# A new order of the first batch's weight splits and loads, with the sums of squares of q and k on GpSimd

### Which function is being tuned?

```python
x = x + xattn(layernorm(x), ctx)
x = x + ffn(layernorm(x))

# xattn, INNER = 16 * 128
q = rms_norm(x @ q_w + q_b, nq_s)
k_txt = rms_norm(ctx[:, 257:] @ k_w + k_b, nkt_s);   v_txt = ctx[:, 257:] @ v_w + v_b
k_img = rms_norm(ctx[:, :257] @ ki_w + ki_b, nki_s); v_img = ctx[:, :257] @ vi_w + vi_b
out = (sdpa(q, k_txt, v_txt) + sdpa(q, k_img, v_img)) @ o_w + o_b
# rms_norm: x * rsqrt(mean(x * x over INNER) + 1e-6) * scale

# ffn: act_quant to 8 bits, weight_quant to -1, 0, 1
h = silu(bitlinear(x, w1)) * bitlinear(x, w3)
y = bitlinear(h, w2)
```

### Which lines change?

The raw loads of the last chunks are issued ahead of a store that stood before them. Splits and scales of chunks stand at other k tiles; the products for the fourth group of the last image key and the last bias row are worked in slots of `core`, on another bank, and the rows of the first two value groups are put in at fixed slots. In the first batch the running sums of squares of q and k are added by GpSimd, after its cast of the same tile, in place of VectorE.

```diff
--- before.py
+++ after.py
@@ -516,10 +516,17 @@
             return gram_bank(k)[:, n * P:(n + 1) * P]
 
         L_ORDER = [3, 2, 0, 1]
-        l_bank = bank[7][0:NB, :]
+        L_BANKS = [bank[7][0:NB, :]] * 3 + [bank[4][0:NB, :]]
         ROW_BANKS = [bank[4], bank[4], bank[3], bank[2]]
         spread_bank = bank[3]
         ROW_SLOT, SPREAD_SLOT = 1, 6
+        KEYS_SLOT = 3
+
+        def row_slot(b, c):
+
+            if b == 0 and c < 2:
+                return 7 + 3 * c
+            return [s for s in range(N_SLOTS) if ("v", c, NT - 1) in ended_in(s)][0]
 
         FFN_AHEAD = 3
         STATS_SLOT, XN_SLOT, XHIGH_SLOT, XLOW_SLOT = 68, 70, 73, 74
@@ -626,23 +633,22 @@
                 load_raw(WV, 0)
                 store_split(10)
                 store_split(11)
+                load_raw(WVI, 0)
                 store_split(12)
-                load_raw(WVI, 0)
                 store_split(13)
+                load_raw(WO, 2)
                 store_split(14)
-                load_raw(WO, 2)
+                load_raw(WO, 3)
                 store_split(15)
-                load_raw(WO, 3)
+                load_raw(WV, 1)
                 store_split(16)
-                load_raw(WV, 1)
+                load_raw(WVI, 1)
                 store_split(17)
-                load_raw(WVI, 1)
                 store_split(18)
                 store_split(19)
                 sp.dma_start(xres[:, :, :], x_view[0]).then_inc(s_xres, 16)
                 for n in range(20, 24):
                     store_split(n)
-                load_row(0, 0)
                 for t in (4, 5, 6):
                     sp.wait_ge(s_wst[t], 16 * [e[2] for e in SPLITS].count(t))
 
@@ -757,9 +763,9 @@
                 for u in range(NU):
                     n = NU * b + u
                     weights(b, u)
-                    if u == 0:
-                        row(b, 0)
-                    if u == 1:
+                    if b == 0 and u == 1:
+                        load_row(0, 0)
+                    if u == (6 if b == 0 else 1):
                         row(b, 1)
                     if u == 7:
                         row(b, 2)
@@ -862,10 +868,19 @@
                 pool.wait_ge(s_qkt, n + 1)
                 pool.tensor_copy((qt, kt)[ph][:, 0, j, :], bufa[:, j % 4, :]).then_inc(s_qkh, 1)
 
+            def square_add(ph, j):
+
+                acc = (acc_q, acc_k)[ph]
+                pool.wait_ge(s_qks, 16 * ph + j + 1)
+                wait(pool, s_acc, sums(ph, j - 1))
+                pool.tensor_tensor(acc[:, :], acc[:, :], bufb[:, j % 4, :], ALU.add).then_inc(s_acc, 1)
+
             def head(b):
 
                 for j in range(H):
                     qk_high(b, 0, j)
+                    if b == 0 and j:
+                        square_add(0, j)
                     if b == 0 and j == 2:
                         context_max(b)
                     if j == 5 and b:
@@ -879,13 +894,15 @@
                         statistics(G_KI23)
                 for j in range(H):
                     qk_high(b, 1, j)
+                    if b == 0 and j:
+                        square_add(1, j)
                     if b == 0 and j == 0:
                         statistics(G_V3)
                     if b == 0 and j == 3:
                         statistics(G_V2)
                     if b == 0 and j == 7:
                         statistics(G_O01)
-                    if b == 0 and j == 10:
+                    if b == 0 and j == 11:
                         statistics(G_V0)
                     if b == 0 and j == 12:
                         statistics(G_O23)
@@ -1073,8 +1090,9 @@
                         split_high(WK, 2)
                         split_high(WKI, 2)
                         split_high(WV, 3)
+                    if b == 0 and j == 5:
                         split_high(WVI, 3)
-                    if b == 0 and j == 5:
+                    if b == 0 and j == 6:
                         split_high(WV, 2)
                     if b == 0 and j == 7:
                         split_high(WK, 3)
@@ -1086,10 +1104,9 @@
                     if b == 0 and j == 10:
                         last_keys(0)
                         split_high(WO, 1)
-                    if b == 0 and j == 12:
+                    if b == 0 and j == 13:
                         split_high(WV, 0)
                         split_high(WVI, 0)
-                    if b == 0 and j == 13:
                         last_keys(1)
                     if b == 0 and j == 14:
                         split_high(WO, 2)
@@ -1099,7 +1116,6 @@
                     split_high(WV, 1)
                     split_high(WVI, 1)
                     last_keys(2)
-                    last_keys(3)
 
             def last_keys(k):
 
@@ -1109,7 +1125,7 @@
                 if k == 0:
                     act.wait_ge(s_ssq, 1)
                 wait(act, s_vls, 16 * k)
-                act.activation(vrow, l_bank, ACT.Identity, scale=csv[0:NB, c:c + 1]).then_inc(s_vle, 1)
+                act.activation(vrow, L_BANKS[k], ACT.Identity, scale=csv[0:NB, c:c + 1]).then_inc(s_vle, 1)
                 act.wait_ge(s_vle, k + 1)
                 act.dma_start(v_last[:, c * 512:(c + 1) * 512], vrow).then_inc(s_vls, 16)
 
@@ -1157,8 +1173,11 @@
                     for job in ended_in(s):
                         if job[0] == "v":
                             v_high(b, job[1], job[2])
-                            if job[2] == NT - 1:
-                                row_high(b, job[1])
+                    for c in range(NC):
+                        if row_slot(b, c) == s:
+                            row_high(b, c)
+                    if b == 0 and s == KEYS_SLOT + 1:
+                        last_keys(3)
                     if s >= LAG_O and (s - LAG_O) % NT == 0:
                         h = (s - LAG_O) // NT
                         if h < H:
@@ -1482,7 +1501,7 @@
                 dst = (qt, kt)[ph]
                 dve.wait_ge(s_qkh, n + 1)
                 dve.tensor_tensor(dst[:, 1, j, :], bufa[:, i, :], dst[:, 0, j, :], ALU.subtract).then_inc(s_qkl, 1)
-                if j and not (n >= 12 and n < H):
+                if j and b:
                     square_add(b, ph, j)
 
             def square_add(b, ph, j):
@@ -1560,10 +1579,6 @@
                     if b == 0 and j == 13:
                         split_low(WK, 1)
                         split_low(WKI, 1)
-                        square_add(0, 0, 12)
-                        square_add(0, 0, 13)
-                    if b == 0 and j > 13:
-                        square_add(0, 0, j)
                 if b == 0:
                     gram_diagonals(G_V3)
                 for j in range(H):
@@ -1579,11 +1594,6 @@
                     if b == NB - 1 and j == 4:
                         layernorm_factors(0)
                 if b == 0:
-                    weight_scales(G_V1)
-                    key_row_scale(1)
-                    v_constants()
-                    v_scales(0)
-                    o_scales(0)
                     split_low(WV, 1)
                     split_low(WVI, 1)
 
@@ -1598,13 +1608,13 @@
                     split_low(WK, 2)
                     split_low(WKI, 2)
                     split_low(WV, 3)
-                    split_low(WVI, 3)
                 if j == 4:
                     weight_scales(G_V2)
                     key_row_scale(2)
                 if j == 5:
+                    split_low(WVI, 3)
+                if j == 6:
                     split_low(WV, 2)
-                if j == 6:
                     gram_diagonals(G_O01)
                 if j == 7:
                     split_low(WK, 3)
@@ -1613,24 +1623,29 @@
                     weight_scales(G_O01)
                     split_low(WVI, 2)
                 if j == 9:
-                    gram_diagonals(G_V0)
                     split_low(WO, 0)
                 if j == 10:
                     split_low(WO, 1)
                 if j == 11:
+                    gram_diagonals(G_V0)
+                if j == 12:
                     weight_scales(G_V0)
                     key_row_scale(0)
-                if j == 12:
                     gram_diagonals(G_O23)
+                if j == 13:
                     split_low(WV, 0)
                     split_low(WVI, 0)
-                if j == 13:
                     weight_scales(G_O23)
                     bias_row(0)
                 if j == 14:
                     gram_diagonals(G_V1)
                     split_low(WO, 2)
                 if j == 15:
+                    weight_scales(G_V1)
+                    key_row_scale(1)
+                    v_constants()
+                    v_scales(0)
+                    o_scales(0)
                     split_low(WO, 3)
                     bias_row(1)
 
@@ -1694,16 +1709,17 @@
                 kind, c, i = job
                 if kind == "v":
                     v_low(b, c, i)
-                    if i == NT - 1:
-                        row_low(b, c)
```

(21 more changed lines are left out.)

### What did one profiled run look like?

The page is one execution under the profiler, slowest core; times in us unless marked ns, Lnnn a source line. Parts: engine busy times, 40 slices in busy tenths (PEclk is TensorE's granted clock), DMA queues, the critical chain, the costliest instruction groups (busy, mean ns, idle before and its releaser), DMA issues.

```text
span 1249.5 us, 21417 instructions
## 1 busy us (share of the span) xinstructions
PE 1181.7 (95%) x6343; PEld 612.9 (49%) x6343; DVE 1080.6 (86%) x3049; ACT 877.0 (70%) x2000; POOL 464.6 (37%) x963
## 2 busy tenths in 40 slices
PE   4995989999999999999999999999999999999998
PEld 2473634434446844444458544444486444444443
DVE  6798969999978689999868799999596999977885
ACT  6987638777467767776487588773865887746774
POOL 1232204555224235554133255551241455542330
PEclk9997899999999999999999999999999999999999
DMA  9957938998886969998968598989865899786553
GB/s 348 394 203 276 363 139 211 200 205 177 173 280 175 281 168 233 187 200 150 280 191 264 183 199 195 213 154 220 277 188 213 218 196 194 157 260 163 106 113 97
DMA packets 404829, 263.84 MB, mean 211 GB/s; under 512 B 348229, under 2 KB 365253, under 8 KB 393450
## 3 DMA queue, kind: packets, MB, share of 16 engines
q1 hardware_dynamic: 404416, 262.36, 80.2%
q10 hardware_dynamic: 298, 0.11, 0.0%
HBM read 138.91 MB, written 36.86 MB: 141 GB/s over the span
## 4 chain that ended last, share of the span: by engine, by line
PE 54%; DVE 18%; issue 13%; ACT 8%; POOL 4%; DMA 3%; DVEq 0%; ACTq 0%; SPq 0%
PE psum L1895 15%; PE psum L1897 15%; PE psum L1896 15%; DVE ring L1733 5%; PE psum L2164 5%; ACT ring L1146 5%; POOL snmax L902 3%; PE psum L2174 3%; DVE ring L1717 3%; DVE ws L1352 1%; DMA pt<-ring 1%; DVE smax L1717 1%; DVE xres L1688 1%; DMA vt<-in_L_xattn_vi_w_dram 1%; ACT ws L971 1%
## 5 line engine op out<-in xcount | busy, mean ns | idle before, releaser
L1146 ACT ACTIVATE ring<-ring,snmax 128x257 f32<-128x257 f32 (+1 forms) x512 | 254.7, 499 | 123.1 <-POOL snmax L902 122.9
L1895 PE MATMUL psum<-xc,ws 128*128 128x255 f16 (+2 forms) x768 | 240.0, 312 | 15.8 <-ACT ring L1033 8.8
L1896 PE MATMUL psum<-xc,ws 128*128 128x255 f16 (+2 forms) x768 | 239.9, 312 | 0.0
L1897 PE MATMUL psum<-xc,ws 128*128 128x255 f16 (+2 forms) x768 | 239.6, 312 | 0.0
L1717 DVE CUSTOM_DVE_ANT_0 ring<-psum,rob,rq 128x257 f32<-128x257 f32 (+1 forms) x512 | 224.9, 477 | 0.0
L1733 DVE SCALAR_TENSOR_TENSOR ring<-ring,srp 128x257 f16<-128x257 f32 (+1 forms) x512 | 223.2, 480 | 0.8 <-ACT ring L1155 0.8
L902 POOL TENSOR_SCALAR snmax<-smax 128x2 f32<-128x2 f32 x256 | 85.5, 334 | 270.6 <-DVE smax L1717 270.6
L912 POOL TENSOR_SCALAR ring<-ring,srec 128x255 f16<-128x255 f32 x256 | 141.9, 554 | 25.3 <-DMA pt<-ring 1.2
L1155 ACT ACTIVATE ring<-ring,srp 128x257 f16<-128x257 f32 x256 | 127.7, 499 | 1.5 <-POOL srp L908 1.5
L863 POOL CAST kt<-ring 128x512 f16<-128x512 f32 x64 | 65.1, 1028 | 124.3 <-ACT ring L1023 124.3
L1895 PE MATMUL psum<-pt,vt 128*128 128x512 f16 x256 | 97.0, 379 | 8.5 <-DMA pt<-ring 7.4
(11 more groups left out here) (286 smaller groups left out, 2415.8 us busy)
## 6 DMA issues: line engine op xcount, KB each, us to landing
ws<-w_split SPq DMA_DIRECT2D x50, 1024.0 KB, 6.8
ws<-w_split SPq DMA_DIRECT2D x60, 512.0 KB, 5.4
w_split<-ws SPq DMA_DIRECT2D x16, 1024.0 KB, 5.4
vt<-in_L_ffn_w_dram SPq DMA_DIRECT2D x8, 704.0 KB, 9.1
w_split<-pt SPq DMA_DIRECT2D x5, 1024.0 KB, 5.9
ffn_t<-vt SPq DMA_DIRECT2D x3, 1408.0 KB, 11.3
qt<-in_L_xattn_q_w_dram SPq DMA_DIRECT2D x8, 512.0 KB, 9.6
vt<-in_ctx_dram SPq DMA_DIRECT2D x4, 1024.0 KB, 5.5
```

The source lines that it names most:

```text
L1146: e = act.activation(exps(n)[:, c0:c1], exps(n)[:, c0:c1], ACT.Exp, bias=snmax[:, n % 8, k:k + 1], accum_out=ssum[:, n % 8, k:k + 1])
L1895: pe.matmul(dst, lh, rh, start=first, stop=False)
L1896: pe.matmul(dst, lh, rl, start=False, stop=False)
L1897: return pe.matmul(dst, ll, rh, start=False, stop=last)
```

### How long did it take before?

| | before |
|---|---|
| time, median of 3 runs | 1248.6 us (1248.26 to 1249.47) |
| profiled execution | 1251.32 us, its span 1249.5 us |
| TensorE matmuls busy | 1181.7 us (95%) |
| VectorE busy | 1080.6 us (86%) |
| ScalarE busy | 877.0 us (70%) |
| GpSimd busy | 464.6 us (37%) |
| DMA | 263.84 MB, mean 211 GB/s |

### Did it help?

Run time went up by 8.2%.

The changed kernel takes 1350.44 us (median, 1350.16 to 1350.71), before 1248.26 us on the same chip: a ratio of 1.0817, 95% interval 1.0805 to 1.0828. It is 102 us slower, where 11 us less had been forecast. The span of the profiled execution is 1348.9 us. VectorE is busy for 1079.9 us (80% of the span), 0.7 us less than before, GpSimd for 510.2 us (38%), TensorE for 1197.6 us (89%).

A forecast was written before the change was run, and what follows sets the result against it. Before the first scores of the first batch TensorE was not the limit; long waits made most of its holes. Gains of 2 + 4 + 3 + 2 = 11 us, of 1248.6, gave 1237.5 us, range 1229 to 1245.

The forecast's parts named there:

- room for it: GpSimd, 5.38 and 7.69 us busy in stretches of 22 and 23 us, has room for adds estimated at 1.2 us each.
- The q tiles: Over q in the first batch TensorE runs without holes, so the sums there on GpSimd win nothing.
- The way to a slower end: GpSimd's adds near 2 us, in one order with casts, cost each of 16 k tiles 0.7 us: 1252 us; slower 0.07.
- VectorE's relief: First batch: 15 sums over k, 0.68 us each, leave VectorE; perhaps 2 to 3 us reach the end, 2 in the sum.
- The order: First batch, before the first scores: a later split, earlier raw loads and moved products shorten waits; 9 us.
- the last vi_w chunk: First-batch wait of 9.0 us, queued behind a store; raw loads issued one store earlier take some 3 to 5 us off.
- one of 8.8 us: First-batch wait for ScalarE's squares behind four chunk splits; moving one split two tiles later takes about 2 us off.
- the two products: Last product for the keys and a bias row, moved from hand-over into score slots; the idle 4 us there should go.

### Why was the prediction wrong?

The prediction was a gain of 11 us: shorter waits by the new order (9 us) and VectorE relieved of 15 sums over k (2 us). The kernel became 102 us slower.

**The main cause.** GpSimd's reductions over the partitions and its adds can't follow each other for free. At each change from one kind to the other GpSimd stands still for 5.7 to 10.5 us, and the change puts 20 such changes into the first batch, 142.0 us of idle time, in one line with the casts and reductions that VectorE waits for (114.8 us in the kernel after, 13.2 us before). Three of the changes, in the k tiles:

```profile
220.54 0.41 POOL L863 PARTITION_ALL_REDUCE astat<-stat  x1 [7.72 <-issue]
220.83 0.68 POOL L869 CAST kt<-ring 128x512 f16<-128x512 f32 x1
228.55 1.25 POOL L876 TENSOR_TENSOR acc_k<-acc_k,ring 128x512 f32<-128x512 f32 x1 [7.05 <-issue]
235.55 0.41 POOL L863 PARTITION_ALL_REDUCE astat<-stat  x1 [5.74 <-issue]
```

With the sums put back on VectorE and the new order kept, the kernel took 1246.99 us. With two plain copies in the place of each add, same waits and about the same work, 1248.86 us. With 30 adds of a single column that nothing needs, 1325.26 us: the changes alone, almost without work, cost 78 of the 103 us. With only the sums of k on GpSimd, and so 10 of the 20 changes, 1296.28 us, which is half of the loss.

At each change the trace has two instructions named MODIFY_POOL_CONFIG, 58 in the kernel after and 18 in the one before, and with copies in place of the adds 18 again. The Trainium skill, "GPSIMD Engine Reference", section 2.1 Instruction dispatch, says that GpSimd's kernels are loadable code and that the first call to a freshly loaded one pays about 6 us, without an instruction in the profile, counted from MODIFY_POOL_CONFIG. The traces agree as far as the shortest gaps go, 5.7 us; the mean here is 7.1 us and the longest 10.5 us, and a gap stands at each change, not at the first alone. That the gap is a load of code is argued from there and not shown, and no load is seen in the DMA traffic: the profile's two DMA queues for instructions moved 52 and 64 packets after, 52 and 63 before. What the runs show is that the gap stands at each change of kind, and that casts and copies make none.

**The step that failed.** The prediction priced an add on GpSimd by its length and asked only whether GpSimd had room for it. The length was right for an undisturbed add (1.2 us estimated, 1.25 us measured); in the mean it was 1.42 us over q and 1.81 us over k, single ones up to 3.37 us, and this is the small part of the miss. What stood around it was not looked at: the reductions between the tiles. The trace of the kernel before had the price: 18.3 us for three reductions behind the scores' multiplications, each with 6.1 us of idle and no releaser ahead of it. They stand at the end of a batch, where nothing else waits for GpSimd, and their code hints at why they are there: they reduce a constant into a tile that nothing reads, under a semaphore named "reductions_rehearsed".

**The q tiles.** The prediction said that TensorE runs without holes over q, so that the sums there win nothing, and put no loss on them. A stretch in which TensorE is busy for 41.01 of 42 us has, by estimate, only the slack of four banks, about 10 us of projections (12 matmuls of 0.216 us a tile). Two gaps of 7 us in a row are more than that. The sums of q made 54 of the 103 us (1350.44 less 1296.28).

**The way to a slower end.** The prediction had GpSimd's adds slowing each k tile by 0.7 us, to 1252 us. (Its own numbers give 1250.8 us: 16 times 0.7 is 11.2 us, less 9 us of the order, on 1248.6 us. The sum of its forecast, 1248.6 less 11, is 1237.6 and not 1237.5 us.) This exists: with real adds and no change of kind in the q and k tiles the kernel took 1258.76 us, 10 to 12 us over the sums on VectorE, and VectorE's subtractions took 1244 and 1053 ns in place of 735 and 686 ns. The Trainium skill, "GPSIMD Engine Reference", section 8 Key points, has the two engines share their interfaces to SBUF when VectorE reads two inputs there; the longer subtractions fit that. It is the smaller part of the loss. The changes with almost no work cost 78 us, the work without changes 10 to 12 us; 13 to 15 of the 103 us are in neither, and what makes them was not tried.

**VectorE's relief.** Forecast at 2 us. With the copies VectorE works none of the sums, and the kernel is not faster than with them (1248.86 against 1246.99 us). Beside the work on GpSimd the rest of VectorE's was slower: its subtractions took 954 and 883 ns beside the copies, 735 and 686 ns without them. What the relief is worth with nothing put on GpSimd instead was not measured.

**The order.** Forecast at 9 us, measured at 1.5 us (with the sums on VectorE, ratio 0.9988, 0.9979 to 0.9997). The waits fell as forecast, from 9.0 to 5.0 us for the last vi_w chunk and from one of 8.8 us to two of about 3 us, and the first score tile came 11.6 us earlier, at 174.01 in place of 185.58 us. The sum counted this as the gain. It said of the two products that they are only moved, and took nothing off for them, though they now stand between score tiles, where TensorE was busy for 31.00 of 31 us: eight tiles later the lead was 4.9 us, and 4.7 us at the last score tile, of which the medians (1.3 to 1.8 us) bear out only a part, as the profiled execution before was a long one (1251.32 us). The product for the last keys took 2.7 us there and the bias row 3.18 us, longer than its 1.82 us before, behind 1.9 us in which TensorE was idle for the norms' diagonals, and at a granted clock of 0.57 in place of 1.00.

### What carries over to other kernels?

Before an operation is given to GpSimd, look at what kind of instruction stands before and behind it there. Here an add that broke into a row of reductions over the partitions brought two gaps of 5.7 to 10.5 us, however small it was; a cast or a copy brought none. Search the trace for idle time of GpSimd that ends in "issue" and for MODIFY_POOL_CONFIG, also where both are hidden: it is the price that a new neighbour would pay on the path. Code that works a result nobody reads can be a sign of such a price. A gap costs only where somebody waits for GpSimd: a single change that was moved into time in which GpSimd waited anyway gave back about 5 us. And work that is moved out of a hole into a full stretch has to be counted again at its new place.

### What did the runs show of the hardware?

- A change from a reduction over the partitions to an add, or from an add to a reduction, left GpSimd idle for 5.7 to 10.5 us (20 changes, 142.0 us); from the scores' multiplications to a reduction it was 6.1 us, three times. From a reduction to these multiplications the mark of a change is there too, but its gap lies hidden in longer waits. Casts and copies stood next to either kind without a gap.
- Two MODIFY_POOL_CONFIG instructions of GpSimd's sequencer stood ahead of each of these gaps: 58 in the kernel after, 18 before, 38 with the sums of k alone on GpSimd.
- An add of 128x1 took 0.18 us on GpSimd and 0.63 us right behind a cast of 1.08 us; the gap ahead of it was as long as ahead of an add of 128x512 (6.88 against 6.94 us for the third).
- Where GpSimd also worked the 128x512 adds from two inputs, VectorE's subtractions of the same shape took 1.05 to 1.24 us in the mean; where it worked two copies in the place of each, 0.88 to 0.95 us; with neither, 0.69 to 0.74 us.
